# Level weights of a gated linear-attention layer: small tiles of the TensorE array, compact in PSUM, instead of full-width products

## The chip, the cores and the metric

One Trainium2 chip. The program runs on 8 cores at once, with no exchange between them: core c works on sequence c // 2 of the four, and the two cores of a pair share the attention work and each return one half of the 256 tokens. The metric is the time of the slowest core in microseconds (us), median of several runs; lower is better.

## The reference, cut to what matters

A decoder layer in float32: x (4 sequences, 256 tokens, width 256) goes through a gated slot attention with 16 heads (as below), then a mixture chosen by token id, then a mixture of six experts with the best two, each with a residual and a layer norm. For one head, with 128 slots:

```python
def step(carry, xs):
    Sk, Sv = carry
    q_t, k_t, v_t, w_t, g_t, b_t = xs
    gt = jnp.exp(g_t)
    bw = b_t[:, :, None] * w_t
    Sk = Sk * gt[:, :, None, :] + k_t[..., :, None] * bw[:, :, None, :]
    Sv = Sv * gt[..., None] + bw[..., None] * v_t[:, :, None, :]
    s = jnp.einsum('bhd,bhdm->bhm', q_t, Sk) * SCALE
    a = jax.nn.softmax(s, axis=-1)
    o_t = jnp.einsum('bhm,bhmd->bhd', a, Sv)
```

The output is a weighted sum of values: o(t) = sum over earlier j of W(j, t) v(j), where W(j, t) sums over the slots m the product a(t, m) * decay(j to t, m) * bw(j, m).

## The kernel before, in words

The scan is not run step by step. Time is split by levels of a binary tree: two tokens j < t belong to level l if they lie in the left and the right half of the same block of 2^l tokens. Level 0 is the diagonal j = t. For a pair of level l the decay from j to t is a product of two factors, one of t (`p_of(par, l)`, running product from the middle of the block) and one of j (`q_of(par, l)`, which already holds bw). So each level is a matrix product over the 128 slots.

The 16 heads go in four **groups** h = 0 to 3 of four heads, each group 4 x 256 = 1,024 columns (`N`), which are 8 blocks of 128 (`NBLK`). `body(h)` of each engine has these parts, in this order:

- the logits, level by level (`a_level`, `t_level`, `s_level`), with the projections of the next group ("pieces", `pe_piece`, each 8 passes of TensorE or 4) strewn between them: pieces 0 to 7 feed the short convolutions (`dve_taps`), pieces 8 and 9 the decay, 10 and 11 the output gate. All pieces use the banks J[0] and J[1] in turn, so a piece waits until the one two before it has been read. Pieces 10 and 11 wait for the two sigmoids (semaphore `sgd`, L884) that ScalarE makes of pieces 8 and 9;
- the softmax: transposes of the logits, `exp` on ScalarE (L1045), transposes back (L700), copies into `a_t` by VectorE (first half, L1230, semaphore `ats[0]`) and ScalarE (second half, L1048, `ats[1]`);
- the **level weights**, which the change concerns. In the order `W_ORDER = (2, 3, 4, 5, 1, 6, 7, 8)`, numbered k = 1 to 8, GpSimd forms `ap_t` = a times the factor of t, only for the 512 columns of right halves (L1484, three buffers, so number k waits until TensorE has done number k - 3); TensorE multiplies (L709 level 0, L737 levels 2 to 5, L547 level 1, whose factor `bwg_t` makes it a mere column sum, L732 levels 6 and 7, L741 level 8) into the PSUM banks TP[0] and TP[1] in turn; VectorE places each level's entries into the 128 x 128 blocks of `wd_t` with a predicated copy under a mask (L1252, L1264). Product k waits for the placement of product k - 2 (semaphore `wps`). Level 8 crosses blocks and is copied whole by ScalarE into `wx_t` (L1054, `wxs`). Between the products TensorE runs piece 8 (after level 0), piece 9 (after k = 1), pieces 10 and 11 and the norm sums of the next group `w_norms(h + 1)` (after k = 4), and at the end `diagonal(h + 1)`, two sums into SP_[0] and SP_[1];
- the outputs (L761, L764), which wait for all placements, `wx_t` and the logarithms of the next group's norms (`act_logs`, L910 table load, L912); then the norm, gate and output projection (L596).

In the last group there are no pieces, norm sums or diagonal of a next one. After it comes the rest of the layer (the two mixtures), which the change leaves alone.

ScalarE's program in that stretch is, in this order: the second half of `a_t`, the last first tap (L870), `act_gates` (four silus and a square L875, L894, with table loads, then the sigmoids L884 and L888), `act_logs`, `wx_t`, `act_exps` of the next group. VectorE's: ten taps (L1113), the sum of the exponentials (L1244), level 0, then the placements, with `qk_product(h + 1)` after k = 2 and `qk1_product(h + 1)` after k = 4, then `first_logits(h + 1)`.

A float32 matrix product shows in the trace as two passes, each with a weight load. The masks come by DMA as float32 into `og_t` and are spread by GpSimd over the eight blocks as bytes (L1404) at the start of the kernel and in group 0.

Of the kernel before, what the change touches and what calls it, by code (L numbers as in the profile page):

```python
# [31 lines left out]
P = 128  # L32
# [16 lines left out]
W_ORDER = (2, 3, 4, 5, 1, 6, 7, 8)  # L49
HALF = N // 2  # L50
# [33 lines left out]
C_COLS = C_CM + (LEVELS - 1) * P  # L84
# [7 lines left out]

M_RIGHT = HALF // NBLK
M_DIAG = (LEVELS - 1) * HALF
M_BLOCK = (LEVELS - 1) * M_RIGHT + P
M_COLS = M_DIAG + N

# [13 lines left out]
def build(nc, a):  # L111
# [36 lines left out]
    wd_t = sbuf("wd_t", N)  # L148
    wx_t = sbuf("wx_t", HALF)
# [24 lines left out]
    ones = cst[:, C_ONE:C_ONE + P]  # L174

# [82 lines left out]
    mks = sem("masks_ready")  # L258
# [50 lines left out]
    wps = sem("weights_placed")  # L309
# [61 lines left out]
    sums_b = w2_t[:, 0:DC * P]  # L371
    FB = [J[0], J[1], TP[0], TP[1], MP[1], SP_[0]]
# [45 lines left out]
    def _(sp):  # L418
# [24 lines left out]
        sp.dma_start(og_t[:, 0:M_BLOCK], a["masks"]).then_inc(d_msk, 16)  # L443
# [72 lines left out]
    def _(pe):  # L516
# [41 lines left out]
        def diagonal(h):  # L558
            pe.wait_ge(qks, 2 * h + 1)
            for half in range(2):  # L560
                cols = slice(half * HC, (half + 1) * HC)
                mm = sum_slots(SP_[half][:, :], qk_t[:, cols])
            mm.then_inc(qkb, 1)
# [46 lines left out]
        def body(h, par, n, last, ahead):  # L610
# [95 lines left out]
            for half in range(2):  # L706
                pe.wait_ge(ats[half], h + 1)
                for i in range(4 * half, 4 * half + 4):
                    mm = nc.tensor.matmul(SP_[half][:, i % 4 * P:(i % 4 + 1) * P], bw_t[:, i * P:(i + 1) * P],  # L709
                                          a_t[:, i * P:(i + 1) * P], start=True, stop=True)  # L710
            mm.then_inc(w_d, 1)
            piece(2 * T_G)

            for k, l in enumerate(W_ORDER, 1):
                pe.wait_ge(aps, 8 * h + k)
                if k <= 2:
                    pe.wait_ge(mxs, 2 * h + 2)
                else:
                    pe.wait_ge(wps, 8 * h + k - 1)
                out = TP[k % 2]  # L720
                ap = ap_t[:, k % APS * HALF:(k % APS + 1) * HALF]
                w2 = HALF // NBLK
                if l == 1:
                    mm = sum_slots(out[:, :], ap)
                    mm.then_inc(w_d, 1)
                    continue

                if l in (LEVELS - 2, LEVELS - 1):
                    u = 1 << (l - 1)
                    for i in range(NBLK):  # L730
                        for o in range(0, w2, u):
                            mm = nc.tensor.matmul(out[2 * o:2 * o + u, i * w2 + o:i * w2 + o + u],  # L732
                                                  q_of(par, l)[:, i * P + 2 * o:i * P + 2 * o + u],
                                                  ap[:, i * w2 + o:i * w2 + o + u], start=True, stop=True)
                elif l < LEVELS:
                    for i in range(NBLK):
                        mm = nc.tensor.matmul(out[:, i * w2:(i + 1) * w2], q_of(par, l)[:, i * P:(i + 1) * P],  # L737
                                              ap[:, i * w2:(i + 1) * w2], start=True, stop=True)
# [17 lines left out]
            pe.wait_ge(wps, 8 * h + 8)  # L756
# [169 lines left out]
    def _(act):  # L926
# [43 lines left out]
        def body(h, par, n, last, ahead):  # L970
# [148 lines left out]
    def _(dve):  # L1119
# [50 lines left out]
        def body(h, par, n, last, ahead):  # L1170
# [75 lines left out]
            if is_first(h):  # L1246
                dve.wait_ge(mks, LEVELS)
            next_weights(h, 1)
            for half in range(2):
                cols = slice(half * HC, (half + 1) * HC)  # L1250

                cp = nc.vector.copy_predicated(wd_t[:, cols], msk[:, M_DIAG + half * HC:M_DIAG + (half + 1) * HC],  # L1252
                                               SP_[half][:, :])
                if half:
                    cp.then_inc(wps, 1)
# [4 lines left out]
            for k, l in enumerate(W_ORDER[:-1], 1):  # L1260
                dve.wait_ge(wps, 8 * h + k)
                next_weights(h, k + 1)
                rows = slice(0, P // 2 if l == LEVELS - 1 else P)
                nc.vector.copy_predicated(right(wd_t[rows, :], l), compact(msk[rows, (l - 1) * HALF:l * HALF], l),  # L1264
                                          compact(TP[k % 2][rows, :], l)).then_inc(wps, 1)
                if k == 2 and not last:
                    qk_product(h + 1, nxt)
                if k == 4 and not last:
                    qk1_product(h + 1, nxt)
            if not last:  # L1270
                first_logits(h + 1, nxt)
# [125 lines left out]
    def _(pool):  # L1397
        nc.gpsimd.memset(c_pow, -0.5).then_inc(cps, 1)
        pool.wait_ge(d_msk, 16)

        def spread_mask(l):
            w = M_RIGHT if l < LEVELS else P
            src = og_t[:, (l - 1) * M_RIGHT:(l - 1) * M_RIGHT + w]
            nc.gpsimd.tensor_copy(msk[:, (l - 1) * HALF:(l - 1) * HALF + NBLK * w].rearrange("p (i t) -> p i t", t=w),  # L1404
                                  src.unsqueeze(1).to_broadcast([P, NBLK, w])).then_inc(mks, 1)

        for l in range(1, LEVELS - 2):
            spread_mask(l)


# [7 lines left out]
        spread_mask(LEVELS - 2)  # L1418

        def body(h, par, n, last, ahead):  # L1420
# [53 lines left out]
            for l in range(LEVELS - 2, LEVELS):  # L1474
                add(l)
                if is_first(h):
                    spread_mask(l + 1)
            pool.wait_ge(ats[0], h + 1)
            pool.wait_ge(ats[1], h + 1)
            for k, l in enumerate(W_ORDER, 1):  # L1480
                if k > APS:
                    pool.wait_ge(w_d, 9 * h + k - APS + 1)
                factor = compact(bwg_t[:, :], 1) if l == 1 else p_right(par, l)
                nc.gpsimd.tensor_tensor(compact(ap_t[:, k % APS * HALF:(k % APS + 1) * HALF], l), right(a_t[:, :], l),  # L1484
                                        factor, ALU.mult).then_inc(aps, 1)
# [95 lines left out]
```

## Time and profile before

| | |
|---|---|
| time, median of 3 runs | 318.62 us (317.23 to 318.83) |
| time of the profiled execution | 318.08 us |
| its span, slowest core (core 7) | 316.3 us |
| spans of the 8 cores | 312.7 to 316.3 us |
| TensorE busy | 290.9 us, 92% |
| VectorE, ScalarE, GpSimd busy | 217.2, 197.0, 159.6 us |
| mean granted TensorE clock | 0.976 to 0.988 of full |

The span is from the first to the last instruction of a core; what lies around it is 1.8 us in this execution. The granted clock is 1 at 2.4 GHz and 0.5 at 1.2 GHz. Busy time of an engine that waits elsewhere says little; the rows below give the order of events in the stretch that changes.

### The profile page before, as it was taken

The numbers are of one execution on the slowest core, as the hardware profiler recorded it, in microseconds if no ns is written. First come the engines' busy times: TensorE is split into PE (matmuls) and PEld (weight loads), VectorE is DVE, ScalarE is ACT, GpSimd is POOL, SyncE is SP. The second block draws the span as 40 slices with busy tenths as digits, with TensorE's granted clock in tenths as the row PEclk, the third lists the DMA queues.
The fourth block names the chain that finished last, engine by engine and source line by source line (L and its number), as shares of the span: only waits on it lengthen the run. The fifth ranks groups of instructions, "written<-read, shape, count | busy, mean of one in ns | idle before, by whom it ended". The sixth has DMA issues, their size and how long they took to land. (4 is left out here: it accounts for less than half of the span.)

```text
span 316.3 us, 5504 instructions; the slowest of 8 cores (312.7 to 316.3 us)
## 1 busy us (share of the span) xinstructions
PE 290.9 (92%) x1984; PEld 253.6 (80%) x1984; DVE 217.2 (69%) x432; ACT 197.0 (62%) x416; POOL 159.6 (50%) x140
## 2 busy tenths in 40 slices
PE   5999899999988999999899999999989897999694
PEld 5677698988957899897789998968878697788592
DVE  1486698989846898895658989955755653446462
ACT  1388989858667994595688846956894402313060
POOL 0215199555656984174787831747899372000000
PEclk9799999999999999999999999999999899999879
DMA  6958631101011222021030000017410000000000
GB/s 177 309 100 273 227 141 51 62 24 67 35 39 63 67 68 66 15 87 33 2 133 3 1 2 0 0 39 275 127 74 3 0 2 2 0 0 0 2 1 17
DMA packets 6251, 20.47 MB, mean 65 GB/s; under 512 B 832, under 2 KB 1232, under 8 KB 5968
## 3 DMA queue, kind: packets, MB, share of 16 engines
q1 hardware_dynamic: 6224, 20.12, 19.9%
q8 instruction: 16, 0.26, 0.4%
q14 instruction: 11, 0.09, 0.1%
HBM read 19.97 MB, written 0.15 MB: 64 GB/s over the span
## 5 line engine op out<-in xcount | busy, mean ns | idle before, releaser
L1113 DVE SCALAR_TENSOR_TENSOR pre<-j,taps_t,pre 128x255 f32<-128x255 f32 (+2 forms) x192 | 77.9, 472 | 15.5 <-ACT pre L870 15.4
L507 PE MATMUL j<-x_t,wts 128*128 128x256 f32 x256 | 62.2, 387 | 4.7 <-DVE pre L1113 2.4
L507 PEld LDWEIGHTS j<-x_t,wts 128*128 128x128 f32 x256 | 47.3, 192 | 14.2 <-issue 8.7
L1484 POOL TENSOR_TENSOR ap_t<-a_t,lev 128x512 f32<-128x512 f32 x28 | 36.2, 1310 | 40.6 <-ACT a_t L1048 24.9
L1464 POOL TENSOR_TENSOR s_t<-s_t,tm_t 128x512 f32<-128x512 f32 x28 | 35.9, 1284 | 19.4 <-DVE tm_t L1197 19.1
L870 ACT ACTIVATE pre<-j,taps_t 128x256 f32<-128x256 f32 x64 | 26.7, 470 | 22.1 <-PE j L507 22.1
L1264 DVE COPY_PREDICATED wd_t<-msk,t 128x512 f32<-128x512 uint8 (+1 forms) x28 | 25.0, 892 | 17.0 <-PE t L547 7.9
L737 PEld LDWEIGHTS t<-ap_t,lev 128*128 128x128 f32 x256 | 30.4, 195 | 1.9 <-issue 1.5
L737 PE MATMUL t<-ap_t,lev 128*128 128x64 f32 x256 | 30.3, 276 | 1.2 <-DVE wd_t L1264 1.2
L666 PE MATMUL s<-am_t,rt_t 128*128 128x128 f32 x224 | 29.9, 278 | 1.4 <-issue 0.6
L666 PEld LDWEIGHTS s<-am_t,rt_t 128*128 128x128 f32 x224 | 27.2, 192 | 2.6 <-issue 1.0
L1197 DVE TENSOR_TENSOR tm_t<-s,lev 128x512 f32<-128x512 f32 x28 | 19.3, 691 | 12.9 <-PE s L666 12.9
L1497 POOL TENSOR_TENSOR sm<-sm 128x2 f32<-128x2 f32 (+1 forms) x3 | 2.0, 654 | 48.8 <-DVE sm L1310 48.8
L630 PEld LDWEIGHTS m<-pre,ap_t 128*128 128x128 f32 x192 | 24.6, 191 | 1.3 <-issue 0.5
L630 PE MATMUL m<-pre,ap_t 128*128 128x128 f32 x192 | 25.4, 275 | 0.0
L1441 POOL TENSOR_TENSOR lev<-lev 128x512 f32<-128x512 f32 x20 | 24.7, 1234 | 0.0
L1433 POOL TENSOR_TENSOR lev<-lev 128x512 f32<-128x512 f32 x20 | 22.7, 1137 | 3.4 <-ACT lev L981 3.4
L1006 ACT ACTIVATE rt_t<-t 128x512 f32<-128x512 f32 x28 | 16.4, 586 | 9.7 <-PE t L646 9.7
L1014 ACT ACTIVATE a_t<-lev 128x512 f32<-128x512 f32 x24 | 15.4, 642 | 4.2 <-POOL lev L1441 2.7
L1180 DVE TENSOR_TENSOR am_t<-m,cst 128x512 f32<-128x512 f32 x24 | 16.4, 683 | 1.0 <-PE m L630 1.0
L933 ACT ACTIVATE ap_t<-pre 128x512 f32<-128x512 f32 x24 | 15.1, 631 | 2.3 <-PE m L630 2.3
L875 ACT ACTIVATE pre<-pre 128x1024 f32<-128x1024 f32 x16 | 16.2, 1047 | 0.1
(187 smaller groups left out, 563.3 us busy)
## 6 DMA issues: line engine op xcount, KB each, us to landing
wts<-in_w_proj SPq DMA_DIRECT2D x16, 512.0 KB, 4.6
wts<-in_w_mix SPq DMA_DIRECT2D x1, 2259.0 KB, 9.8
wts<-in_w_low SPq DMA_DIRECT2D x8, 256.0 KB, 3.6
beta_b<-beta_scratch SPq DMA_DIRECT2D x4, 512.0 KB, 5.2
wo_t<-in_w_o SPq DMA_DIRECT2D x4, 512.0 KB, 6.2
pre<-in_w_ctx SPq DMA_DIRECT2D x1, 1024.0 KB, 5.8
cst<-in_consts SPq DMA_DIRECT2D x1, 576.0 KB, 10.7
og_t<-in_masks SPq DMA_DIRECT2D x1, 288.0 KB, 9.8
```

The lines of the kernel that those rows point to most:

```text
L507: mm = nc.tensor.matmul(out, wts[:, o:o + P], x_t[:, c * T:(c + 1) * T], start=(c == 0), stop=(c == DC - 1))
L630: mm = nc.tensor.matmul(out[:, b * P:(b + 1) * P], left_stationary(keys, kl_t, b, l), right_of_batch(queries, b, l), start=True, stop=True)
L666: mm = nc.tensor.matmul(out[:, b * P:(b + 1) * P], buf(rt_t, l)[:, b * P:(b + 1) * P], buf(am_t, l)[:, b * P:(b + 1) * P], start=True, sto ...
L737: mm = nc.tensor.matmul(out[:, i * w2:(i + 1) * w2], q_of(par, l)[:, i * P:(i + 1) * P], ap[:, i * w2:(i + 1) * w2], start=True, stop=True)
L870: nc.scalar.activation(pt(par, which)[:, s * T:(s + 1) * T], J[i % 2][:, j * T:(j + 1) * T], ACT.Copy, scale=tap_col(h, s, which, TAPS - 1 ...
L1113: nc.vector.scalar_tensor_tensor(y[:, n:T], J[i % 2][:, j * T:(j + 1) * T - n], tap_col(h, s, which, TAPS - 1 - n), y[:, n:T], ALU.mult, A ...
L1197: nc.vector.tensor_tensor(compact(buf(tm_t, l), l), compact(SP_[l % 2][:, :], l), decay, ALU.mult).then_inc(sms, 1)
L1264: nc.vector.copy_predicated(right(wd_t[rows, :], l), compact(msk[rows, (l - 1) * HALF:l * HALF], l), compact(TP[k % 2][rows, :], l)).then_ ...
L1433: nc.gpsimd.tensor_tensor(halves(p_of(par, l), u)[:, :, 1, :], hp[:, :, 1, :], hp[:, :, 0, u - 1:u].to_broadcast([P, N // (2 * u), u]), AL ...
L1441: nc.gpsimd.tensor_tensor(halves(q_of(par, l), u)[:, :, 0, :], halves(qv, u)[:, :, 0, :], hp[:, :, 1, u - 1:u].to_broadcast([P, N // (2 * ...
L1464: nc.gpsimd.tensor_tensor(dst, dst, src, ALU.add).then_inc(sas, 1)
L1484: nc.gpsimd.tensor_tensor(compact(ap_t[:, k % APS * HALF:(k % APS + 1) * HALF], l), right(a_t[:, :], l), factor, ALU.mult).then_inc(aps, 1)
```

## The change

All levels up to 5 lie inside blocks of 32 tokens. Level 0 and levels 1 to 5 are now formed only there: for each of the 8 blocks of 128 and each of its four 32-token parts q, one product with a stationary of 32 columns (a 32-column tile of the array), which writes to PSUM partitions 32q to 32q + 31. The moving operand has 32 columns at level 0 and 16 (right halves only) at the others. That is 32 products per level where there were 8 (and where level 1 had one sum over 512 columns; it is now an ordinary product with `q_of` = `bw_t` and the factor `p_right`). The result is compact: 256 columns at level 0, 128 at the others.

- Levels use four banks in turn (`WB`). VectorE selects level 0 by a product with a small mask from PSUM into a new compact tile `ws_t` (128 x 256), and levels 2, 3, 4, 5, 1 by predicated copies of 128 x 128 into it (semaphore `wsl`). The masks are a quarter as wide, come as bytes by DMA straight into `msk`, and GpSimd spreads none.
- Level 6 keeps its 16 products but writes them compactly; VectorE copies them in two copies of 32 partitions x 256 into `wd_t` (`w6s`). Level 7 has the same 8 products; ScalarE now copies it (64 x 512, `w7s`).
- ScalarE, after `act_logs`, copies the four 32-partition strips of `ws_t` (256 columns each) into the diagonal squares of `wd_t` (`wps`), then level 7, then `wx_t`.
- Level 8 is now written to SP_[1], so the second half of `diagonal(h + 1)`, which writes there too, waits for `wxs`. Level 0 waits for both halves of `a_t` before its first product. The outputs wait for `wps`, `w6s`, `w7s` and `wxs`.

```diff
-            for half in range(2):
-                pe.wait_ge(ats[half], h + 1)
-                for i in range(4 * half, 4 * half + 4):
-                    mm = nc.tensor.matmul(SP_[half][:, i % 4 * P:(i % 4 + 1) * P], bw_t[:, i * P:(i + 1) * P],
-                                          a_t[:, i * P:(i + 1) * P], start=True, stop=True)
-            mm.then_inc(w_d, 1)
+            def near_tiles(bank, stationary, moving, width):
+                for i in range(NBLK):
+                    for q in range(P // TS):
+                        n = i * (P // TS) + q
+                        mm = nc.tensor.matmul(bank[q * TS:(q + 1) * TS, i * width:(i + 1) * width],
+                                              stationary[:, n * TS:(n + 1) * TS], moving[:, n * width:(n + 1) * width],
+                                              start=True, stop=True)
+                return mm
+
+            pe.wait_ge(ats[0], h + 1)
+            pe.wait_ge(ats[1], h + 1)
+            near_tiles(WB[0], bw_t, a_t, TS).then_inc(w_d, 1)
...
-                if k <= 2:
+                if k in (2, 3):
                     pe.wait_ge(mxs, 2 * h + 2)
-                else:
-                    pe.wait_ge(wps, 8 * h + k - 1)
-                out = TP[k % 2]
+                elif 4 <= k <= 7:
+                    pe.wait_ge(wsl, 6 * h + k - 3)
+                elif k == 8:
+                    pe.wait_ge(wsl, 6 * h + 6)
+                out = WB[k]
...
-                if l == 1:
-                    mm = sum_slots(out[:, :], ap)
...
+                if l <= W_SMALL:
+                    mm = near_tiles(out, q_of(par, l), ap, TS // 2)
+                elif l == 6:
...
+            act.wait_ge(wsl, 6 * h + 6)
+            tiles = lambda x, w: x.rearrange("p (i t) -> p i t", t=w)
+            for q in range(P // TS):
+                rows = slice(q * TS, (q + 1) * TS)
+                nc.scalar.activation(tiles(wd_t[rows, :], P)[:, :, q * TS:(q + 1) * TS],
+                                     tiles(ws_t[rows, :], TS), ACT.Copy).then_inc(wps, 1)
+            act.wait_ge(w_d, 9 * h + 8)
+            nc.scalar.activation(wd_t[0:P // 2, :].rearrange("p (i t) -> p i t", t=P)[:, :, P // 2:P],
+                                 WB[7][0:P // 2, :].rearrange("p (i t) -> p i t", t=P // 2), ACT.Copy).then_inc(w7s, 1)
             act.wait_ge(w_d, 9 * h + 9)
-            nc.scalar.activation(wx_t[:, :], TP[LEVELS % 2][:, :], ACT.Copy).then_inc(wxs, 1)
+            nc.scalar.activation(wx_t[:, :], WB[8][:, :], ACT.Copy).then_inc(wxs, 1)
...
-                nc.vector.copy_predicated(right(wd_t[rows, :], l), compact(msk[rows, (l - 1) * HALF:l * HALF], l),
-                                          compact(TP[k % 2][rows, :], l)).then_inc(wps, 1)
+                nc.vector.copy_predicated(right(ws_t[:, :], l), compact(msk[:, (l - 1) * TR:l * TR], l),
+                                          compact(WB[k][:, 0:TR], l)).then_inc(wsl, 1)
```

`WB` is `[SP_[0], SP_[1], TP[0], TP[1], SP_[0], SP_[1], TP[0], TP[1], SP_[1]]` for k = 0 to 8.

## Rows read from the trace of the kernel before

**Rows 1.** The page: its head, busy time by engine, and the placements' group.

```profile
span 316.3 us, 5504 instructions; the slowest of 8 cores (312.7 to 316.3 us)
PE 290.9 (92%) x1984; PEld 253.6 (80%) x1984; DVE 217.2 (69%) x432; ACT 197.0 (62%) x416; POOL 159.6 (50%) x140
...
L1264 DVE COPY_PREDICATED wd_t<-msk,t 128x512 f32<-128x512 uint8 (+1 forms) x28 | 25.0, 892 | 17.0 <-PE t L547 7.9
```

**Rows 2.** Span and mean granted clock of two of the cores.

```profile
core 5: 314.8 us, clock 0.987
...
core 7: 316.3 us, clock 0.976
```

**Rows 3.** TensorE in order of time, group 0: start, length, line, passes, idle before.

```profile
72.66 1.45 PE L700 MATMUL m<-cst,am_t 128*128 128x128 f32 x8
74.14 2.02 PE L709 MATMUL s<-a_t,bw_t 128*128 128x128 f32 x16
...
81.81 3.76 PE L737 MATMUL t<-ap_t,lev 128*128 128x64 f32 x32 [0.41 <-DVE wd_t L1264]
85.40 1.95 PE L511 MATMUL j<-g_t,wts 128*128 128x256 f32 x8
87.19 1.88 PE L547 MATMUL m<-rt_t,ones_f 128*128 128x512 f32 x4
88.90 1.02 PE L547 MATMUL t<-ap_t,ones_f 128*128 128x512 f32 x2
89.86 0.70 PE L732 MATMUL t<-ap_t,lev 128*32 128x32 f32 x32
91.49 1.12 PE L732 MATMUL t<-ap_t,lev 128*64 128x64 f32 x16 [0.94 <-DVE wd_t L1264]
92.53 1.16 PE L741 MATMUL t<-ap_t,lev 128*128 128x128 f32 x8
93.53 1.88 PE L547 MATMUL s<-tm_t,ones_f 128*128 128x512 f32 x4
95.25 0.61 PE L761 MATMUL m<-vc_t,wd_t 128*128 128x128 f32 x4
```

**Rows 4.** ScalarE in order of time, the same stretch of group 0.

```profile
74.14 0.60 ACT L1048 ACTIVATE a_t<-m 128x512 f32<-128x512 f32 x1 [0.42 <-PE m L700]
74.64 0.83 ACT L870 ACTIVATE pre<-j,taps_t 128x256 f32<-128x256 f32 x2
...
83.08 1.08 ACT L884 ACTIVATE pre<-j 128x512 f32<-128x512 f32 x2
...
89.09 1.28 ACT L910 ACT_TABLE_LOAD   x1 [0.86 <-PE m L547]
90.39 1.27 ACT L912 ACTIVATE rt_t<-m,sm 128x512 f32<-128x512 f32 x2
93.73 0.60 ACT L1054 ACTIVATE wx_t<-t 128x512 f32<-128x512 f32 x1 [2.08 <-PE t L741]
```

**Rows 5.** VectorE in order of time, group 0: last taps, sum of exponentials.

```profile
73.91 4.03 DVE L1113 SCALAR_TENSOR_TENSOR pre<-j,taps_t,pre 128x254 f32<-128x254 f32 x10
77.85 1.21 DVE L1244 TENSOR_REDUCE sm<-am_t 128x8 f32<-128x1024 f32 x1
```

**Rows 6.** GpSimd in order of time, group 0: the first four factors.

```profile
74.89 5.24 POOL L1484 TENSOR_TENSOR ap_t<-a_t,lev 128x512 f32<-128x512 f32 x4 [6.35 <-ACT a_t L1048]
```

**Rows 7.** All engines in order of time, last group: first factors, and `wx_t`.

```profile
250.53 3.96 POOL L1484 TENSOR_TENSOR ap_t<-a_t,lev 128x512 f32<-128x512 f32 x3 [5.54 <-ACT a_t L1048]
...
265.06 0.60 ACT L1054 ACTIVATE wx_t<-t 128x512 f32<-128x512 f32 x1 [14.67 <-PE t L741]
```

**Rows 8.** Windows of core 7, last group: length, busy time by engine, granted clock.

```profile
244.00:248.00 4.00, 2.12 (x17) 1.65 (x15) 3.00 (x7) 1.89 (x6) 0.99 (x1) 1.00 0.00 0
250.00:252.00 2.00, 2.00 (x12) 2.00 (x11) 1.66 (x3) 0.39 (x1) 1.47 (x2) 0.53 0.00 0
252.00:254.00 2.00, 2.00 (x14) 2.00 (x13) 1.09 (x2) 0.00 (x0) 2.00 (x3) 0.62 0.00 0
```

More of the change, by code:

```diff
@@ L49 @@
 W_ORDER = (2, 3, 4, 5, 1, 6, 7, 8)
+W_SMALL = 5
+TS = 32
 HALF = N // 2
@@ L442, in _ @@
             load_kind(0, which)
-        sp.dma_start(og_t[:, 0:M_BLOCK], a["masks"]).then_inc(d_msk, 16)
+        sp.dma_start(msk[:, :], a["masks"]).then_inc(d_msk, 16)
         for which in (T_S, T_V):
@@ L560, in diagonal @@
             for half in range(2):
+                if half and h > 0:
+                    pe.wait_ge(wxs, h)
                 cols = slice(half * HC, (half + 1) * HC)
@@ L1244, in body @@
             nc.vector.tensor_reduce(zs, a_n[:, :].rearrange("p (i m) -> p i m", m=P), AX.X, ALU.add).then_inc(zrs, 1)
-            if is_first(h):
-                dve.wait_ge(mks, LEVELS)
             next_weights(h, 1)
[L1249 to L1255, printed above, removed]
+            if h > 0:
+                dve.wait_ge(wps, 4 * h)
+            tiles = lambda x, w: x.rearrange("p (i t) -> p i t", t=w)
+            nc.vector.tensor_tensor(tiles(ws_t[:, :], TS), tiles(WB[0][:, 0:NBLK * TS], TS),
+                                    diag_mask.unsqueeze(1).to_broadcast([P, NBLK, TS]), ALU.mult).then_inc(wsl, 1)
             dve.wait_ge(zrs, h + 1)
             nc.vector.scalar_tensor_tensor(zz, zs, NORM_EPS, zs, ALU.mult, ALU.mult).then_inc(zzs, 1)
-            for k, l in enumerate(W_ORDER[:-1], 1):
-                dve.wait_ge(wps, 8 * h + k)
+            if is_first(h):
+                dve.wait_ge(d_msk, 16)
+            for k, l in enumerate(W_ORDER[:W_SMALL], 1):
+                dve.wait_ge(wsl, 6 * h + k)
                 next_weights(h, k + 1)
-                rows = slice(0, P // 2 if l == LEVELS - 1 else P)
-                nc.vector.copy_predicated(right(wd_t[rows, :], l), compact(msk[rows, (l - 1) * HALF:l * HALF], l),
-                                          compact(TP[k % 2][rows, :], l)).then_inc(wps, 1)
+                nc.vector.copy_predicated(right(ws_t[:, :], l), compact(msk[:, (l - 1) * TR:l * TR], l),
+                                          compact(WB[k][:, 0:TR], l)).then_inc(wsl, 1)
                 if k == 2 and not last:
@@ L1269, in body @@
                     qk1_product(h + 1, nxt)
+            next_weights(h, 7)
+            for o in range(0, P, 2 * TS):
+                rows = slice(o, o + TS)
+                nc.vector.tensor_copy(tiles(wd_t[rows, :], P)[:, :, o + TS:o + 2 * TS],
+                                      tiles(WB[6][rows, 0:NBLK * TS], TS)).then_inc(w6s, 1)
             if not last:
@@ L1398, in _ @@
         nc.gpsimd.memset(c_pow, -0.5).then_inc(cps, 1)
[L1399 to L1408, printed above, removed]
         def w_beta(h, par):
@@ L1482, in body @@
                     pool.wait_ge(w_d, 9 * h + k - APS + 1)
-                factor = compact(bwg_t[:, :], 1) if l == 1 else p_right(par, l)
                 nc.gpsimd.tensor_tensor(compact(ap_t[:, k % APS * HALF:(k % APS + 1) * HALF], l), right(a_t[:, :], l),
-                                        factor, ALU.mult).then_inc(aps, 1)
+                                        p_right(par, l), ALU.mult).then_inc(aps, 1)
             if not last:
@@ L1549 @@
                             axis=1).astype(np.float32)
+    diag = (t[:, None] % TS == np.arange(TS)[None]).astype(np.float32)
+    consts = np.concatenate([consts, diag], axis=1)
     masks = []
-    for l in range(1, LEVELS):
+    for l in range(1, W_SMALL + 1):
         h = 1 << l - 1
-        r = t[(t // h) % 2 == 1]
-        m = (t[:, None] // (2 * h) == r[None] // (2 * h)) & ((t[:, None] // h) % 2 == 0)
-        masks.append(m)
-    masks = np.concatenate(masks + [np.eye(P)], axis=1).astype(np.float32)
+        r = t[(t // h) % 2 == 1][:TS // 2]
+        j = t % TS
+        m = (j[:, None] // (2 * h) == r[None] // (2 * h)) & ((j[:, None] // h) % 2 == 0)
+        masks.append(np.tile(m, (1, NBLK)))
+    masks = np.concatenate(masks, axis=1).astype(np.uint8)
     same = {
```

41 lines of the change are left out of this document (20 added, 21 removed).

## The prediction

> **What bounds the kernel now.** I read the page first: TensorE is busy 290.9 of 316.3 us [rows 1], so a change pays only where it takes time from TensorE or from what TensorE waits for. Then the cores: the slowest, core 7, has a lower mean clock than core 5 and is 1.5 us longer [rows 2]. Then the timelines of each engine through the level weights of group 0. TensorE runs there without a break except for two waits for a placement by VectorE, 0.41 us ahead of k = 3 and 0.94 us ahead of level 7 [rows 3]. The same pattern stands in groups 1 and 2, with the same two waits; the last group differs, having no pieces.
>
> Two other engines run close behind. ScalarE goes without a break from its copy of `a_t` at 74.14 to the end of the sigmoids at 84.16; it then idles until pieces 10 and 11 and the norm sums come [rows 4]. GpSimd needs 5.24 us for four factors, 1.31 each [rows 6].
>
> **What TensorE saves.** A product with 128 stationary columns and 64 moving ones costs as much as a wide one: 32 passes from 81.81 to 85.40, so 1.8 us a level [rows 3]. Level 0 takes about 1.85 (2.02 less the tail of the last pass that the next work overlaps; the tail is 1.88 - (95.25 - 93.53) = 0.16). Level 1 takes 89.86 - 88.90 = 0.96.
>
> The small tile is in the trace already: level 6 is 32 passes of 32 stationary and 32 moving columns in 0.70 us [rows 3]. Less the tail that is 0.54 us, 17 ns a pass; with the tail, 22 ns. A new level is 64 passes, twice level 6: 1.08 us by the first figure, 1.4 us by the second. Level 6 used two strips in alternation and the new levels use four, and their moving operand is mostly half as wide, so less than 1.08 is possible (I put 0.54 us as the low end, half of that). I take 1.08, the nearest form. TensorE then gains 0.8 at level 0, four times 0.7 at levels 2 to 5, loses 0.1 at level 1, and gains the two waits of 1.35: about 5 us a group, if nothing else held it.
>
> One rule of the Trainium skill speaks against this. "TensorE: Matmul & The Clock Gate", part 1, section "Wait — 56ns, not 53.3ns?", says that matmuls never start closer together than about 25 ns, however narrow. The trace has 32 passes in 0.70 us, at most 22 ns each [rows 3], so the measurement decides against it here. By the rule a level would be 1.6 us, and the result is that of the second rival below.
>
> **Where that gain stops, groups 0 to 2.** I put the new order of events on group 0's clock.
> - Level 0 must now wait for both halves of `a_t`: ScalarE's is done at 74.74 [rows 4], where TensorE started before at 74.14. Level 0 runs 74.8 to 75.9, piece 8 (half of 87.19 - 85.40, 0.9) to 76.8, k = 1 to 77.9.
> - Piece 9 waits for the last taps, done at 77.94 [rows 5]: to 78.9. Then k = 2, 3, 4 to 82.1. GpSimd's fourth factor is there at 80.1 [rows 6]; VectorE selects level 0 after its sum, at 79.06 [rows 5], in time for k = 4.
> - Piece 10 needs the first sigmoid: 83.08 + 0.54 = 83.62 [rows 4]. ScalarE's work ahead of it is unchanged, so TensorE stands idle 1.6 us and starts at 83.7 instead of 85.40. **This is the new bound**: 1.7 us gained, not 3.3.
> - The norm sums start at 85.5 instead of 87.19. ScalarE's logarithms then end at 91.66 - 1.7 = 89.96 [rows 4].
> - ScalarE's additions: four strips of 256 columns, by the pair of 256-column taps (0.83, so 0.41 each [rows 4]) 1.66; level 7 by the pair of 512-column sigmoids 0.54; then `wx_t` 0.60. That ends at 92.76. No row shows a copy of 32 partitions; I bound a strip by 0.27 (half of a 512-column copy's 0.54) and 0.60 (as much as a whole one), 1.1 to 2.4 for the four, and take the 256-column row because it has the same column count.
> - TensorE meanwhile: norm sums to 87.2, k = 5 to 88.3, level 6 to 88.9, level 7 to 90.0, level 8 (its factor needs k = 5 done plus 1.31: 89.7) to 91.0, first half of the diagonal to 91.9. The second half waits for `wxs`: starts 92.9, ends 93.75. **A second new wait**, 1.0 us. The outputs start at 93.75 instead of 95.25: 1.5 us gained. Behind this wait on TensorE's queue stand the outputs, the output projection of the group before and the transposes; all shift together.
>
> VectorE loses most of nine placements of 0.7 to 0.9 us a group [rows 1] and gets about 2.5 us of small ones, all beside TensorE's work; it is worth nothing beyond the two waits. If that cover went, it would still be less work than now. The masks: 0.2 MB less by DMA and GpSimd's spreading gone, beside projections that do not wait for either: nothing. ScalarE's exps of the next group follow `wx_t` and come 1.5 us sooner, as everything else.
>
> Three groups at 1.5: 4.5 us. The bounds of a strip move it to 0.7 to 2.1 a group. A level of 1.4 us instead of 1.08 brings pieces 10 and 11 at 83.8, so costs nothing: the idle 1.6 us swallows it.
>
> **The last group.** No pieces and no ScalarE work: before, TensorE set the pace from 250 on, the slower for a clock of 0.53 and 0.62 between 250 and 254 [rows 8]. Now GpSimd does: eight factors of 1.31 from 250.53 end at 261.0 [rows 7, 6], level 8 follows with its 1.16 [rows 3], `wx_t` can start at 262.3 instead of 265.06 [rows 7]: 2.8 us. ScalarE's strips are done by then. Of this, about 1.7 us is what the low clock took from core 7 (two windows of 2 us at 0.53 and 0.62); a core without the fall gains 1.1. Core 7: 316.3 - 4.5 - 2.8 = 309.0. Core 5: 314.8 - 4.5 - 1.1 = 309.2. The slowest core is about 309.2, 7.1 us less. The profiled execution took 318.08, and goes to 311.0; the median of the runs is 0.54 above it, which gives **311.5 us**.
>
> **The rivals.**
> - *Forecast* (0.56): ScalarE holds TensorE in three groups, GpSimd in the last. 309 to 313.5 us.
> - *Small passes are dearer than level 6 shows* (0.16), because four strips in turn or 128 instructions of TensorE per level, three levels in a row, are dispatched slower than one block of 64. For it: no such long block stands in the trace. Against: 17 to 22 ns measured. Up to 22 ns a pass nothing is lost. At 25 ns (1.6 us a level) piece 10 starts at 84.6, a gain of 0.8, k = 5 and its followers take 0.5 more, the outputs gain 0.6; the last group gains 2.2. In all 4.0: 314.6 us. Break-even for pieces 10 and 11 is 1.76 us a level, 27.5 ns.
> - *The clock falls in the last group* (0.09). TensorE now works in bursts at GpSimd's pace. Before, core 7 fell at 250 after 4 us in which TensorE was busy 2.12 [rows 8]. If it falls ahead of the outputs, some 3.5 us of outputs and projection take twice as long: 315.
> - *The clock falls in groups 0 to 2* (0.10), **slower**. Three levels of small passes and then 1.6 us of idleness stand ahead of pieces 10 and 11 and the norm sums. If the clock is 1.2 GHz there, their 3.5 us become 7.0, and the group loses 3.5 - 1.5 = 2.0. In all three groups, with the last group's gain lost too: 318.6 + 6.0 = 324.6. It decides from two of three groups on (311.5 + 7 = 318.5, no change). Against it: the wait of 0.94 with small passes on both sides did not lower it before: the four passes of the diagonal after it took 1.88 us, as did the four of the norm sums ahead of it [rows 3].
> - *More than forecast* (0.07): ScalarE's strips cost 0.27 and the last group gains more: 308 to 309.
> - The remaining 0.02: something unseen.
>
> **How the numbers follow.** A measurement of this kernel can tell about 0.5%, 1.6 us, from no change. Faster than that means under 317.0: the forecast, the better case, nearly all of the second case and the third, a little of the fourth: 0.82. Within it: the worse ends of the second and the fourth, 0.08. Slower: the fourth, and passes over 30 ns, 0.10. The range leaves out the better case's end and the fourth: 308.5 to 316.5 us. The likeliest case's own is 309 to 313.5.
>
> **What would show it.** In the changed kernel: a level of small tiles lasts about 1.1 us, start to start; TensorE stands about 1.6 us ahead of piece 10 with ScalarE's sigmoid as its releaser, and about 1.0 us ahead of the second diagonal sum with `wx_t` as its releaser; the distance from L700's start to the outputs' start falls from 22.6 us to 21.1 in groups 0 to 2; strips take about 0.41 us each; in the last group TensorE waits for GpSimd's factors at each level and `wx_t` starts 11.8 us after the first factor instead of 14.5; the granted clock stays at 1 in groups 0 to 2. The prediction is wrong if a level lasts over 1.5 us, if TensorE's clock is 0.5 over pieces 10 and 11, or if the first wait is absent, which would mean that ScalarE's chain was not what held it.

## The result and the profile after

The changed kernel takes 321.15 us in the median of 20 runs, the kernel before 318.71. The ratio of comparable runs is 1.0042, with a 95% interval of [1.0023, 1.0061]: no gain, and a small loss. Such a ratio counts only executions near the fastest of the same kernel with both dies of the chip at the same clock, 12 of the changed kernel's 20 here and too few in experiments 9, 10 and 12, which are therefore read from the cores of an undisturbed die. The medians of all runs lie 0.8% apart: seven of the 20 executions took 322.7 to 323.4 us, each with one or two cores above 320. Forecast was 311.5, range 308.5 to 316.5, with 0.82 on faster. **The prediction was wrong.** The profiled execution took 319.04 us.

The page of the changed kernel: span, busy time and instructions by engine, and the queue that brings instructions.

```profile
span 316.9 us, 7922 instructions; the slowest of 8 cores (308.7 to 316.9 us)
PE 278.5 (88%) x3192; PEld 238.2 (75%) x3192; DVE 203.0 (64%) x428; ACT 205.6 (65%) x436; POOL 158.9 (50%) x132
...
q8 instruction: 25, 0.41, 0.5%
```

TensorE is busy 12.4 us less than in [rows 1], yet the span is 0.6 us longer: busy time went, and idleness took its place. The kernel has 1208 passes more (3192 against 1984), so 2416 more instructions of TensorE. The same line of the page of the kernel before:

```profile
q8 instruction: 16, 0.26, 0.4%
```

A packet of this queue is 16 KB in both kernels (0.41 MB in 25, 0.26 MB in 16). Spans and clocks of two cores of the changed kernel, the quickest and one of the slowest:

```profile
core 3: 308.7 us, clock 0.971
...
core 6: 316.9 us, clock 0.946
```

Before, all cores lay between 312.7 and 316.3 [rows 1]. Now core 3 is where the forecast put the slowest (309.2), and core 6 is 8.2 us behind it. TensorE of core 3 in order of time, group 0, to be laid beside [rows 3]:

```profile
72.47 1.46 PE L709 MATMUL m<-cst,am_t 128*128 128x128 f32 x8
74.71 0.75 PE L719 MATMUL s<-a_t,bw_t 128*32 128x32 f32 x64 [0.78 <-ACT a_t L1063]
75.50 1.10 PE L518 MATMUL j<-f_t,wts 128*128 128x256 f32 x4
76.53 0.74 PE L719 MATMUL s<-ap_t,lev 128*32 128x16 f32 x64
77.91 1.10 PE L518 MATMUL j<-f_t,wts 128*128 128x256 f32 x4 [0.64 <-DVE pre L1137]
78.94 1.32 PE L719 MATMUL t<-ap_t,lev 128*32 128x16 f32 x128
80.13 0.71 PE L719 MATMUL s<-ap_t,lev 128*32 128x16 f32 x63
83.55 0.18 PE L719 MATMUL s<-ap_t,lev 128*32 128x16 f32 x1 [2.71 <-issue]
83.67 1.97 PE L518 MATMUL j<-g_t,wts 128*128 128x256 f32 x8
85.48 1.88 PE L554 MATMUL m<-rt_t,ones_f 128*128 128x512 f32 x4
...
92.71 1.12 PE L554 MATMUL s<-tm_t,ones_f 128*128 128x512 f32 x2 [1.09 <-ACT wx_t L1078]
93.67 0.61 PE L776 MATMUL m<-vc_t,wd_t 128*128 128x128 f32 x4
```

The outputs start 21.2 us after the transposes (93.67 - 72.47), forecast 21.1. The waits for `a_t`, the taps and `wx_t` are those forecast. One row is strange: of the 64 passes of k = 4, 63 run at 80.13 and the last comes alone at 83.55, after 2.71 us put down to "issue": nothing that the profile shows held it, no semaphore, no data. Core 1, the same stretch, and then its windows (length, busy time and count of TensorE, weight loads, VectorE, ScalarE and GpSimd, granted clock, DMA):

```profile
81.56 0.18 PE L719 MATMUL s<-ap_t,lev 128*32 128x16 f32 x1 [2.75 <-issue]
81.69 3.77 PE L518 MATMUL j<-g_t,wts 128*128 128x256 f32 x8
85.25 3.12 PE L554 MATMUL m<-rt_t,ones_f 128*128 128x512 f32 x4
```

```profile
78.00:80.00 2.00, 0.81 (x91) 0.73 (x80) 1.94 (x3) 1.98 (x3) 2.00 (x2) 1.00 0.46 135
...
82.00:84.00 2.00, 2.00 (x6) 1.55 (x6) 1.65 (x2) 0.21 (x1) 1.10 (x1) 0.50 0.03 8
```

The same wait stands here, and behind it the granted clock is 0.50, that is 1.2 of 2.4 GHz. Pieces 10 and 11 take 3.77 us for core 3's 1.97 and the norm sums 3.12 for 1.88; the group takes 24.2 us, more than before the change. The clock also falls where no wait is put down to "issue". Core 6, group 1, held by ScalarE's sigmoid alone:

```profile
144.93 2.81 PE L518 MATMUL j<-g_t,wts 128*128 128x256 f32 x8 [2.44 <-ACT pre L899]
147.54 2.77 PE L554 MATMUL m<-rt_t,ones_f 128*128 128x512 f32 x4
```

Core 1 had nearly the same wait in its group 1, 2.43 us, and there the pieces took 1.97. Of the 24 stretches (eight cores, three groups) six have no wait put down to "issue" ahead of piece 10, and the clock fell in four of them; of the other 18 it fell in seven.

From the start of the transposes to that of the outputs, in us, for each kernel, read from the TensorE timelines of all eight cores. The stretches between are unchanged by the edit (37.6, 39.5 and 30.2 us).

| kernel | groups 0 to 2, each | last group | slowest span |
|---|---|---|---|
| before | 22.6 | 17.2 or 18.1 | 316.3 |
| forecast | 21.1 | 15.3 | 309.2 |
| after | 13 of 24 at 21.1 to 21.2; 11 at 22.7 to 25.5 | 15.9 to 18.1 | 316.9 |
| e1_tiles64 | group 0: 22.4 to 22.5 on six cores, 20.9 on two; others 20.8 to 20.9 but for one of 22.3 | 15.2 to 15.3 | 311.5 |
| e7_tiles64_mid | 20.8 to 20.9, all 24 | 15.2 to 15.4 | 307.9 |

Core 3 has three groups of 21.2. Core 6 has 25.5, 22.8, 22.8 and 17.0, in all 88.1, where the forecast for the slowest core was 85.9 - 7.3 = 78.6. That is the missed gain: 9.5 us, of which the start of the kernel, 2.1 us earlier on core 6 than on before's core 7, hides some.

### The profile page after: what moved, and what is told of

Same layout as the page of the kernel before. It is cut to its first block and busy times, and to the rows that moved or that the text cites. A ratio compares the mean times of both kernels' runs of the same rounds, so it can differ in the third digit from the quotient of the medians.

```text
span 316.9 us, 7922 instructions; the slowest of 8 cores (308.7 to 316.9 us)
## 1 busy us (share of the span) xinstructions
PE 278.5 (88%) x3192; PEld 238.2 (75%) x3192; DVE 203.0 (64%) x428; ACT 205.6 (65%) x436; POOL 158.9 (50%) x132
## 5 line engine op out<-in xcount | busy, mean ns | idle before, releaser
L1137 DVE SCALAR_TENSOR_TENSOR pre<-j,taps_t,pre 128x255 f32<-128x255 f32 (+2 forms) x192 | 77.9, 473 | 14.8 <-ACT pre L885 14.8
L1494 POOL TENSOR_TENSOR ap_t<-a_t,lev 128x512 f32<-128x512 f32 x28 | 39.8, 1447 | 37.8 <-ACT a_t L1063 25.5
L1477 POOL TENSOR_TENSOR s_t<-s_t,tm_t 128x512 f32<-128x512 f32 x28 | 35.9, 1283 | 19.8 <-DVE tm_t L1221 19.6
L1446 POOL TENSOR_TENSOR lev<-lev 128x512 f32<-128x512 f32 x20 | 22.7, 1135 | 3.4 <-ACT lev L996 3.4
L1429 POOL TENSOR_TENSOR pre<-pre,beta_b 128x1024 f32<-128x1024 f32 x4 | 9.4, 2356 | 21.8 <-DMA beta_b<-beta_scratch 21.8
L1029 ACT ACTIVATE a_t<-lev 128x512 f32<-128x512 f32 x24 | 15.4, 642 | 4.2 <-POOL lev L1454 2.7
L1285 DVE COPY_PREDICATED ws_t<-msk,s 128x128 f32<-128x128 uint8 x12 | 4.8, 398 | 18.0 <-PE s L719 17.9
L655 PE MATMUL t<-cst,a_t 128*128 128x128 f32 x96 | 14.5, 274 | 0.5 <-ACT a_t L1029 0.5
```

What stands on the lines that cost most here:

```text
L1137: nc.vector.scalar_tensor_tensor(y[:, n:T], J[i % 2][:, j * T:(j + 1) * T - n], tap_col(h, s, which, TAPS - 1 - n), y[:, n:T], ALU.mult, A ...
L1446: nc.gpsimd.tensor_tensor(halves(p_of(par, l), u)[:, :, 1, :], hp[:, :, 1, :], hp[:, :, 0, u - 1:u].to_broadcast([P, N // (2 * u), u]), AL ...
L1477: nc.gpsimd.tensor_tensor(dst, dst, src, ALU.add).then_inc(sas, 1)
```

## The experiments

Two theories. **Supply**: TensorE's instructions reach it in packets of 16 KB, and the level weights use them up faster than packets come. (Experiment 6 shows the stops 128 passes apart; a pass is a weight load and a matmul, so that is 256 instructions a packet. The counts agree: 6384 instructions of TensorE fill 24.9 such packets and 25 came, 3968 before the change fill 15.5 and 16 came.) **Clock**: the idle time ahead of pieces 10 and 11 lowers TensorE's clock, whatever made it. The rival to both: the small passes are dear in themselves.

**1. e1_tiles64: tiles of 64 columns.** Half as many instructions for the same products (336 in place of 656 from level 0 to piece 10); level 6 becomes an ordinary small level.

```diff
-W_SMALL = 5
-TS = 32
+W_SMALL = 6
+TS = 64
```

> The changed kernel with parts of 64 tokens instead of 32: 16 products per level (level 6 among them) instead of 32, each with 64 stationary and 32 moving columns (64 at level 0), two strips of 64 partitions for ScalarE. Half as many TensorE instructions per level, twice the columns. Theory A (TensorE runs out of instructions: the 16 KB packets of the instruction queue come at least 3.5 us apart in the dense stretches, and the idle time put down to issue stands every 126 passes): a level takes about 1.0 us, 16 KB last about 4 us, so no wait put down to issue above 0.5 us stands in the level weights, and with the shorter idle time fewer falls of the clock; 309 to 312 us. Theory B (the waits are those of other engines, and the small tiles only lower the clock): waits of the same size remain in the same places, 317 to 321 us.

Ratio 0.988 [0.9839, 0.992], but its executions spread: two took 321.5 and 321.7 us, each with one core above 319. Core 3, group 0:

```profile
77.67 1.10 PE L718 MATMUL s<-ap_t,lev 128*64 128x32 f32 x32
80.46 3.56 PE L517 MATMUL j<-g_t,wts 128*128 128x256 f32 x8 [1.69 <-ACT pre L891]
83.81 2.02 PE L553 MATMUL m<-rt_t,ones_f 128*128 128x512 f32 x4
```

No wait put down to "issue" is left in the level weights of any core. The wait ahead of piece 10 is now 1.69 us and ScalarE's. But here the clock falls after it: 3.56 us for two pieces. That happened after 7 of the 24 waits of this length, six of them in group 0. Both theories have their part.

**2. e2_warm_last: idle products in the last group,** 32-column tiles kept.

```diff
+            if last:
+                keep_warm(4, out=J[0])
...
+                if last and k < 7:
+                    keep_warm(2, out=J[0])
```

> The changed kernel, in the last group alone with extra products of the identity, which nothing reads, into an idle bank: four ahead of the transposes of the logits, five ahead of the transposes of the exponentials, two after level 0 and after each of k = 1 to 6. Theory C (the last group's gain was lost to the clock, which was 0.5 from level 0 to the outputs on all eight cores): the granted clock stays at 1 in the last group, the outputs and the projection after them run at full speed, and 3 to 5 us are gained: 315 to 318 us. Theory A alone (instructions run short): the extra instructions make the waits longer, 0 to 2 us slower than the changed kernel.

Ratio 1.0053 [1.002, 1.0087]. The mean clock rose to 0.966 to 0.984, but the last group took 17.6 to 18.5 us. The added products (each is two passes, four instructions) take 0.65 us after every level, and waits for instructions of 0.64, 0.95 and 1.06 us stand on core 3. Here the filler costs more than the clock, and the 3 to 5 us expected did not come.

**3. e3_warm_all: the same, and eight such products (32 instructions) ahead of piece 10 in groups 0 to 2.**

```diff
                 if k == 4:
+                    if not last:
+                        keep_warm(8, out=MP[0])
```

> As e2, and in groups 0 to 2 eight more such products into MP[0] ahead of piece 10, where TensorE waits for the sigmoids. If the falls of the clock in groups 0 to 2 come from that wait, they vanish on most cores, the spread of the cores shrinks, and another 1 to 3 us are gained against e2. If it is the shortage of instructions that starves TensorE, the added 32 instructions change little or cost up to 1 us a group.

Ratio 1.0106 [1.0059, 1.0153]; groups 0 to 2 took 22.0 to 25.9 us, with waits for instructions of up to 2.8 us. Piece 10 started 12.1 to 14.8 us after the transposes, where core 3 of the changed kernel has 11.2. A filler of many passes adds to the shortage that it should hide.

**4. e4_tiles64_warm: experiment 1 with the filler** (six products in the middle).

> e1 and e3 together (six products ahead of piece 10). If both the shortage of instructions (A) and the clock (C) cost time, this is the fastest: 305 to 309 us, all cores within 3 us of each other. If only A mattered, it equals e1; if only C, it equals e3.

Ratio 0.9861 [0.9811, 0.991], groups 0 to 2 at 20.8 to 20.9 on all cores, clock 0.987 to 0.989; the last group took 17.7 to 17.8, 2.4 us longer than in experiment 1. Its idle products stand between the levels with no gap left and no wait for GpSimd, so TensorE sets the pace there.

**5. e5_shift: sixteen more passes at the start of the kernel,** nothing else. If waits stand where a packet ends, they move by sixteen passes.

```diff
-        keep_warm(9, ones_f[:, :], J[1])
+        keep_warm(17, ones_f[:, :], J[1])
```

> The changed kernel with 17 instead of 9 products of ones by ones at the very start, while TensorE waits for its first data: 16 more passes, 32 more instructions, hours before the level weights, all dependences there as they are. Theory A (a wait put down to issue is a boundary between two 16 KB packets of instructions): every such wait moves 16 passes earlier in the program. In group 0 it stands with 17 passes of k = 4 left instead of 1; in group 2 with 50 left of k = 1 instead of 34 and 56 left of k = 3 instead of 40. Theory B (a data dependence that the profile does not show): the waits stay where they are, with 1, 34 and 40 left.

One profiled execution, so no interval. Group 0's last pass of k = 4 became 17 passes on all eight cores. In group 2 the changed kernel has, on core 6:

```profile
201.89 0.49 PE L719 MATMUL s<-ap_t,lev 128*32 128x16 f32 x34 [1.33 <-issue]
...
205.92 0.53 PE L719 MATMUL t<-ap_t,lev 128*32 128x16 f32 x40 [1.58 <-issue]
```

and with the shift, core 1, groups 0 and 2:

```profile
80.54 0.32 PE L719 MATMUL s<-ap_t,lev 128*32 128x16 f32 x17 [2.49 <-issue]
...
194.96 0.62 PE L719 MATMUL s<-ap_t,lev 128*32 128x16 f32 x50 [0.91 <-issue]
...
198.44 0.66 PE L719 MATMUL t<-ap_t,lev 128*32 128x16 f32 x56 [1.02 <-issue]
```

1, 34 and 40 became 17, 50 and 56, on every core that shows the wait. The waits belong to places in the stream of instructions, not to the work: **supply is shown**. The last group, which the edit leaves alone, took 18.8 to 20.2 us, where the changed kernel took 15.9 to 18.1: its last stop moved from level 7 (at most 0.47 us) into level 6 (1.35 to 2.17 us). So what a stop costs depends on where it falls.

**6. e6_double_last: levels 1 to 5 of the last group issued twice,** so that passes alone set the pace.

```diff
+                    if last:
+                        near_tiles(out, q_of(par, l), ap, TS // 2)
                     mm = near_tiles(out, q_of(par, l), ap, TS // 2)
```

> The changed kernel with the near levels of the last group (k = 1 to 5) computed twice over, same operands and same output, so 128 passes and 256 instructions a level. TensorE's own work is 1.2 us a level (9 to 10 ns a pass), less than GpSimd's 1.31. Theory A (instructions arrive at 16 KB in 3.5 us at best): each doubled level takes 3.4 to 3.7 us, and the distance from the first level's start to the outputs in the last group grows by 9 to 12 us. Rival (the array or GpSimd sets the pace): 0 to 1 us longer.

The last group took 26.9 to 27.6 us, some 9 to 12 more, as the supply theory had it. Core 3:

```profile
250.61 0.46 PE L719 MATMUL s<-ap_t,lev 128*32 128x16 f32 x20 [0.32 <-issue]
...
254.16 1.90 PE L719 MATMUL t<-ap_t,lev 128*32 128x16 f32 x127 [1.65 <-issue]
257.71 0.47 PE L719 MATMUL t<-ap_t,lev 128*32 128x16 f32 x20 [1.65 <-issue]
...
261.54 0.47 PE L719 MATMUL s<-ap_t,lev 128*32 128x16 f32 x20 [1.92 <-issue]
...
265.09 0.51 PE L719 MATMUL s<-ap_t,bw_t 128*32 128x16 f32 x22 [1.64 <-issue]
```

The stream resumes every 3.55 us (once 3.83); on the other seven cores the steps are 3.55 to 4.1 us. Its DMA view from 250 to 268 us:

```profile
DMA packets 5, 0.08 MB, mean 5 GB/s; under 512 B 0, under 2 KB 0, under 8 KB 0
...
q8 instruction: 5, 0.08, 1.8%
```

Five packets of 16 KB for five such starts: 128 passes per 3.55 us, 28 ns a pass sustained, while a burst runs them at 9 ns at full clock and 15 at half. No other transfer ran in this stretch, so it is not crowding by data that spaces these packets.

The Trainium skill ("Runtime: NRT & Kernel Launch", section "Instruction fetch mechanics") says that an engine's sequencer refills its instruction buffer in blocks of 16 KiB, 256 instructions; the packets agree. It also says that the fetch is hidden because dispatch is slower than the refill; here waits of 1.6 to 1.9 us recur at each of the last four blocks, so the measurement decides against that.

**7. e7_tiles64_mid: 64-column tiles, and six idle products ahead of piece 10** in groups 0 to 2 only.

```diff
+TS = 64
...
                 if k == 4:
+                    if not last:
+                        keep_warm(6, out=MP[0])
```

> e1 with the six idle products ahead of piece 10 in groups 0 to 2 alone, nothing added in the last group. In e1 the level weights took 22.5 us in group 0 where the clock fell and 20.8 where it did not, and the last group 15.3; in e4 20.8 in all three, but 17.7 in the last. So 20.8 three times and 15.3: the slowest core about 309 us of span, 311 us, ratio 0.977 to the kernel before. If the added products only hide the reading of the clock and cost as much as they save, it equals e1.

310.39 us, ratio 0.9771 [0.9741, 0.9801]: faster, by about 2%. All 24 groups take 20.8 to 20.9. Core 3, group 0:

```profile
81.30 1.60 PE L526 MATMUL m<-cst 128*128 128x128 f32 x12
83.06 1.97 PE L517 MATMUL j<-g_t,wts 128*128 128x256 f32 x8 [0.16 <-ACT pre L893]
84.86 1.88 PE L553 MATMUL m<-rt_t,ones_f 128*128 128x512 f32 x4
```

Against experiment 1 only the idle products differ: they fill the wait for the sigmoid, and the pieces run in 1.97 us in place of 3.56. With such a filler none of the 24 stretches shows a fall, nor does any in experiments 4, 8 and 11; without it 7 of 24 do. **The clock's part is shown.**

**8. e8_strips_vector: the same, with the strips copied by VectorE,** off ScalarE's chain.

```diff
-                nc.scalar.activation(tiles(wd_t[rows, :], P)[:, :, q * TS:(q + 1) * TS],
-                                     tiles(ws_t[rows, :], TS), ACT.Copy).then_inc(wps, 1)
...
+                nc.vector.tensor_copy(tiles(wd_t[rows, :], P)[:, :, q * TS:(q + 1) * TS],
+                                      tiles(ws_t[rows, :], TS)).then_inc(wps, 1)
```

> e7 with the strips copied from the compact tile into the blocks by VectorE, after its last selection, instead of by ScalarE. If ScalarE's chain (logarithms, strips, level 7, level 8) is what the second sum of the diagonal waits for, 1.1 us a group in the changed kernel, the outputs start 0.8 to 1.1 us sooner in groups 0 to 2 and the time falls by 2 to 3 us against e7. If another wait stands right behind it (VectorE's own products for the next group), less than 1 us.

Ratio 0.9806 [0.9748, 0.9864], groups 0 to 2 at 21.1 to 21.2: 0.35 slower each than experiment 7, where a gain of 2 to 3 us in all was expected from the second wait. Core 3, both engines:

```profile
91.16 3.61 DVE L1282 COPY wd_t<-ws_t 64x512 f32<-64x512 f32 x2
...
92.64 0.60 ACT L1066 ACTIVATE wx_t<-s 128x512 f32<-128x512 f32 x1 [0.50 <-PE s L747]
```

Counted from piece 10, `wx_t` starts 0.3 us sooner than in experiment 7 and is now held by TensorE. But a strip costs VectorE 1.8 us, where it took ScalarE 0.64 in experiment 7, and the outputs start at 94.87, when the strips end. This expectation missed; it also took the wait of 1.1 us from the changed kernel, when in experiment 7 about 0.4 was left of it. The last group took 15.2 to 15.3 us on six cores and 18.7 on two. On those two no instruction was late: the clock was 0.50 over nearly all of it, and a level took 1.7 us for the 1.2 of the others.

**9. e9_wide_mid and 10. e10_wide_mid_last: 32-column tiles with a filler of few instructions,** two products of 512 columns (8 instructions) ahead of piece 10; the second kernel has three wide products in the last group too.

```diff
+                    if not last:
+                        wide(2, 512, MP[0])
```

> The changed kernel (32-token parts) with two idle products of 512 columns ahead of piece 10 in groups 0 to 2: 4 passes of 0.43 us, 8 instructions, in place of the 32 instructions that e3 added. If the level weights of 22.7 to 25.5 us that some cores show in groups 0 to 2 are the clock falling after TensorE's wait ahead of piece 10, all cores come to 21.2 in all three groups, except where the last pass of k = 4 is late, and the slowest core gains 2 to 4 us: ratio 0.985 to 0.995 to the kernel before. If the shortage of instructions itself costs the time there, nothing changes, 1.004.

> e9, and in the last group one such product of 512 columns ahead of each of the two transposes of the softmax and one of 384 ahead of level 0, so that the clock stays at 1 there. If the clock made the last group 15.9 to 18.1 us where 15.3 were forecast, it comes to 15.3 to 15.9 on all cores, another 1 to 2 us. If GpSimd and the instruction packets (768 instructions of levels 0 to 5 are three packets, 10.5 us) set it, it stays at 16 to 17.

Group 1 took 21.1 to 21.2 on all eight cores in both kernels, group 2 21.1 to 22.3 on the undisturbed ones (the 22.0 and 22.3 with stops for instructions, not a fallen clock); the changed kernel has 22.7 to 22.8 on three cores in group 1 and on four in group 2. The tiles are the same and eight instructions were added, so those 1.6 us a group were the clock. But the gain of 2 to 4 us expected of the whole kernel did not come: the undisturbed cores of experiment 9 took 315.8 to 319.8 us, and experiment 10's one execution without a disturbed die 321.48. Group 0 became longer (22.6 to 26.4, before the filler 21.2 to 25.5); core 0 of the second kernel:

```profile
80.40 0.18 PE L727 MATMUL s<-ap_t,lev 128*32 128x16 f32 x1 [2.52 <-issue]
80.50 3.51 PE L531 MATMUL m<-cst,ones_f 128*128 128x512 f32 x4
83.81 2.10 PE L518 MATMUL j<-g_t,wts 128*128 128x256 f32 x8
```

The filler stands behind the late pass, and itself runs at half the clock: a filler placed behind the levels does not reach into a wait for instructions. In the last group of experiment 10 the clock was 1 at the start, and it took 18.2 to 19.8 us all the same; core 0 again, with one window:

```profile
250.33 1.11 PE L727 MATMUL t<-ap_t,lev 128*32 128x16 f32 x104 [0.76 <-issue]
...
254.09 0.54 PE L727 MATMUL s<-ap_t,lev 128*32 128x16 f32 x41 [2.07 <-issue]
...
257.87 0.48 PE L755 MATMUL t<-ap_t,lev 128*32 128x32 f32 x10 [1.94 <-issue]
```

```profile
258.00:260.00 2.00, 2.00 (x26) 1.94 (x25) 0.83 (x2) 0.00 (x0) 0.00 (x0) 0.50 0.00 0
```

4.8 us of waits for instructions stand there, with the clock at 1 until 254. Behind them it is 0.50 again, over levels 7 and 8. So a filler at the start does not hold the clock through the stops: here the stops came first, and the fallen clock added to them.

**11. e11_tiles64_wide: 64-column tiles with wide fillers in all groups.**

> The 64-token parts of e1 with two idle products of 384 columns ahead of piece 10 (8 instructions where e7 had 24) and the last group's three of e10. Level weights 20.8 three times and 15.2 in the last group, the clock at 1 throughout: as e7 within 0.5 us, 310.4.

Ratio 0.9751 [0.9682, 0.982], groups 20.8, last 15.2 on seven cores, clock 0.987 to 0.992 but for one core. It can't be told from experiment 7. On the remaining core, number 5, the last group took 18.1 and the mean clock was 0.972, so these fillers do not always hold the clock there.

**12. e12_before_wide: the kernel before with two wide fillers in its last softmax.**

> Control: the kernel before with the two idle products of 512 columns in the softmax of the last group. Four of its cores showed the clock at 0.5 after that stretch and 18.1 us instead of 17.2. All cores come to 17.2: up to 0.9 us less, ratio 0.997 to 1.0. So keeping the clock up by itself is worth less than 1 us in the kernel before.

On cores 2 to 7 the groups took 22.6 and 17.2 and the spans were 313.4 to 316.7; the lowest run was 317.64, that of the kernel before in these rounds 317.83. So a held clock alone is worth next to nothing to the kernel before: at most the 0.9 us between 18.1 and 17.2. The gain of experiments 7 and 11, 7 to 8 us, is that of the small tiles, once nothing takes it back.

## Why the prediction was wrong

**Steps that held.** Level 0 waits for `a_t` (0.78 us) and piece 9 for its taps (0.64). Piece 10 starts when ScalarE's sigmoid is there, 11.2 us after the transposes, in 23 of 24 groups. (In experiment 1 the wait for it is 1.69, forecast 1.6, but with tiles of 64 columns whose level happens to cost about the 1.08 us that the sum had for 32.) The second diagonal sum waits for `wx_t` (1.09, forecast 1.0). Core 6's strips took 1.71 us (forecast 1.66):

```profile
92.28 1.71 ACT L1072 ACTIVATE wd_t<-ws_t 32x256 f32<-32x256 f32 x4
```

The groups in which the clock held took 21.1 to 21.2, as forecast, and the core with three of them 308.7 us.

**One step that failed: the price of a level, 1.08 us from level 6's single block.** The price itself was too high, not too low: 128 passes of two levels start at 78.94 and the next work at 80.13, so 0.60 us a level, 9 ns a pass. Level 0, whose passes have the same 32 moving columns as level 6's but go to four strips instead of two, took 12 ns a pass (74.71 to 75.50, 64 passes); level 6 in the same trace took 20 (87.89 to 88.52, 32 passes). But a block of 32 passes, 64 instructions, is a quarter of a packet and shows nothing of how packets follow each other. The term that was missing is the supply over the whole stretch: 656 instructions between the softmax and piece 10, where no row of TensorE in [rows 3] waits for "issue". The rival "small passes are dearer" named dispatch over long blocks as its reason, but priced it as a rate per pass with a break-even of 27.5 ns. The sustained rate found is 28, but it comes as full stops of up to 2.75 us at fixed places. In groups 0 to 2 they alone made piece 10 late once in 24 times (core 6, group 0, by 2.7 us); elsewhere the wait for the sigmoid swallowed them. In the last group nothing swallows them.

**The step that cost most in groups 0 to 2: "the granted clock stays at 1 in groups 0 to 2", 0.10 for its rival.** The evidence against the rival was a wait of 0.94 us without a fall [rows 3]. The wait forecast was 1.6, and it became 2.4 to 2.75 in one piece, or was split by stops, because faster levels finish earlier and the last pass of k = 4 comes late. After 1.69 us the clock fell 7 times in 24 (experiment 1); in the changed kernel it fell in 11 of 24 groups, and took 1.6 to 3.0 us in each. The worst, 25.5 on core 6, has both causes: TensorE waited 1.79, 0.44 and 2.34 us for instructions, and piece 10 started 13.9 us after the transposes where core 3 has 11.2 (2.7 us late), and then lost 1.7 us more to the clock. The rival's form was right and its chance much too low: since the slowest of eight cores sets the time, one core with a fall in all three groups is enough. Its price was too high: it doubled all 3.5 us of the pieces and norm sums, but the clock came back within them, and the most that a fall took was 3.0.

**The last group.** GpSimd was to set the pace, 15.3 us; it took 15.9 to 18.1. Core 6:

```profile
257.27 0.77 PE L719 MATMUL s<-ap_t,lev 128*32 128x16 f32 x41 [0.18 <-POOL ap_t L1494]
258.88 0.50 PE L719 MATMUL s<-ap_t,lev 128*32 128x16 f32 x21 [0.84 <-issue]
...
261.18 2.21 PE L750 MATMUL t<-ap_t,lev 128*64 128x64 f32 x16
263.31 2.08 PE L754 MATMUL s<-ap_t,lev 128*128 128x128 f32 x8
```

At first GpSimd does set it, then comes the packet's end, and levels 7 and 8, on the path here, run at half the clock (4.3 us where [rows 3] has 2.3). Core 3 had the same order of waits, with stops of 1.08 and 0.20 us, but its clock was back for level 8 (1.16 us): 15.9. That puts about 0.6 of core 6's 1.7 us above forecast on supply and 1.1 on the clock; it is a comparison of two cores, and no experiment separates the two. With half of the instructions and no filler the forecast of 15.3 was met on all 16 cores of experiments 1 and 7 (15.2 to 15.4), though two cores of experiment 8 show the clock alone making it 18.7. The prediction also mis-sized what the low clock had cost core 7 there before: it said 1.7 us, and the cores without the fall were 0.9 us quicker (17.2 for 18.1).

**Sum.** Groups 0 to 2 of core 6: 25.5 + 22.8 + 22.8 - 3 x 21.1 = 7.8 us above forecast, 2.7 of them the late packet and 5.1 the clock; the last group 1.7. The 9.5, less the 2.1 of its earlier start, plus 0.5 elsewhere, is the 7.9 between core 7's forecast of 309.0 and 316.9.

Still open: why a packet takes 3.55 us to replace, and why the fall of the clock takes one core and spares another with the same wait (core 3 had 2.71 us in group 0 and kept 1).

## What to carry to other kernels

Where a wide product is cut into many small ones, count instructions per microsecond over the whole stretch, not the time of one pass: beyond 256 instructions in 3.5 us TensorE stood still at fixed places here. Choose the largest tile that still gives the saving: 64 columns cost about 1.0 us a level against 0.6, time that was idle anyway, and with the wait filled the ratio became 0.977. And price a new wait together with the clock after it, on the worst of all cores. If it can't be removed, fill it, and where instructions are short, with few wide passes: 32 instructions made groups 0 to 2 longer (experiment 3), eight brought group 1 to 21.2 on every core (experiments 9 and 10).

## What the runs showed of the hardware

- Passes with 32 stationary and 16 moving columns in four strips start 9 ns apart: 64 of them in 0.60 us.
- TensorE's instructions come in 16 KB packets of 128 passes; when it outran them (experiment 6, all cores), the stream resumed every 3.55 to 4.1 us.
- A wait of 1.69 us was followed by the half clock in 7 of 24 cases, one of 0.94 us in none of 24 (kernel before, groups 0 to 2).
- A strip of 64 partitions by 512 columns took VectorE 1.8 us, with GpSimd at work beside it, and ScalarE 0.64 (1.28 for two). That GpSimd is the reason wasn't tried.
